# A third of the later edge gathers moved beside the node pairs through DRAM, and two PSUM evacuations moved from ScalarE to VectorE in a graph attention kernel

**Trace summary.** The page is one execution under the profiler, slowest core; times in us unless marked ns, Lnnn a source line. Parts: engine busy times, 40 slices in busy tenths (PEclk is TensorE's granted clock), DMA queues, the critical chain, the costliest instruction groups (busy, mean ns, idle before and its releaser), DMA issues.

```text
span 1556.1 us, 27452 instructions
## 1 busy us (share of the span) xinstructions
PE 1371.3 (88%) x8027; PEld 1197.2 (77%) x8027; DVE 1036.4 (67%) x3142; ACT 761.1 (49%) x2168; POOL 811.8 (52%) x749
## 2 busy tenths in 40 slices
PE   7699999999999998888898888887988797888893
PEld 5588888888888887777777777776877686767782
DVE  4688877777777785665556566665665665656684
ACT  3454555555555554544444444454554344444462
POOL 1544444344344446565656565655656465656545
PEclk9899999999999999897988897988988798989897
DMA  5887767666676642232323233333323232323211
GB/s 189 259 272 261 231 219 235 223 225 219 215 236 222 221 154 86 74 84 81 94 80 89 86 99 84 101 94 89 107 94 97 75 113 89 100 89 102 89 44 42
DMA packets 95660, 216.62 MB, mean 139 GB/s; under 512 B 29653, under 2 KB 33433, under 8 KB 95512
## 3 DMA queue, kind: packets, MB, share of 16 engines
q1 hardware_dynamic: 67096, 145.52, 28.2%
q0 software_dynamic: 28416, 69.35, 15.2%
HBM read 145.06 MB, written 77.79 MB: 143 GB/s over the span
## 4 chain that ended last, share of the span: by engine, by line
PE 69%; another core or an unknown queue 13%; issue 8%; DVE 5%; ACT 3%; DMA 1%; POOL 1%; DVEq 0%; SPq 0%; POOLq 0%; ACTq 0%
PE bank L1136 35%; PE bank L1116 21%; PE bank L1128 5%; PE bank L1149 2%; PE bank L1148 2%; PE bank L1145 1%; PE bank L1166 1%; DVE sd L846 1%; ACT area L670 1%; ACT mv_part L651 1%; DVE alpha L878 0%; PE bank L1172 0%; PE bank L1178 0%; DMA area<-bq_dram 0%
## 5 line engine op out<-in xcount | busy, mean ns | idle before, releaser
L518 POOL DMA_INDIRECT rows_in<-xrows_dram,slot x392 | 409.1, 1044 | 129.5 <-issue 101.0
L1116 PE MATMUL bank<-w_y,xT 128*128 128x256 f32 x1568 | 372.5, 384 | 24.2 <-DVEq L801 10.7
L1136 PE MATMUL bank<-w_kv,sd 128*128 128x512 f32 x1176 | 351.0, 433 | 13.8 <-issue 12.5
L1116 PEld LDWEIGHTS bank<-w_y,xT 128*128 128x128 f32 x1568 | 288.5, 192 | 58.9 <-DVE y L811 11.1
L1136 PEld LDWEIGHTS bank<-w_kv,sd 128*128 128x128 f32 x1176 | 231.8, 207 | 66.3 <-issue 27.1
L509 POOL TENSOR_TENSOR rstd<-var,half 128x4 f32<-128x4 f32 x98 | 119.6, 1220 | 284.7 <-DVE var L819 283.1
L603 ACT ACTIVATE square<-y 128x256 f32<-128x256 f32 x392 | 159.8, 409 | 182.0 <-DVE var L819 123.0
L533 POOL DMA_INDIRECT out_dram<-area,where x196 | 209.3, 1068 | 71.4 <-issue 58.4
L1136 PE MATMUL bank<-w_s,sd 128*128 128x256 f32 x1176 | 211.9, 315 | 22.5 <-issue 22.1
L1136 PE MATMUL bank<-w_q,sd 128*128 128x264 f32 x1176 | 199.9, 307 | 0.3 <-issue 0.3
L1136 PEld LDWEIGHTS bank<-w_e,e_part 128*128 128x128 f32 x1176 | 177.6, 200 | 28.1 <-issue 9.5
(11 more groups left out here) (126 smaller groups left out, 1856.0 us busy)
## 6 DMA issues: line engine op xcount, KB each, us to landing
xT<-xt_dram SPq DMA_DIRECT2D x98, 512.0 KB
out_dram<-y SPq DMA_DIRECT2D x98, 512.0 KB
eT<-et_dram SPq DMA_DIRECT2D x98, 256.0 KB
dst_all<-dst_row_dram SPq DMA_DIRECT2D x49, 256.0 KB
rows_in<-xrows_dram,slot POOLq DMA_INDIRECT x392
out_dram<-area,where POOLq DMA_INDIRECT x196
bounds<-area SPq DMA_DIRECT2D x74, 4.0 KB
area<-flag_rows_dram SPq DMA_DIRECT2D x28, 28.0 KB
```

Source lines behind the costliest of these rows:

```text
L518: nc.gpsimd.indirect_dma_start(out=rows_in[:, t % RIN, i, :], out_offset=None, in_=xrows, in_offset=bass.IndirectOffsetOnAxis(ap=slot[:, t ...
L1116: ins = nc.tensor.matmul(node_bank(p)[:, i * D:(i + 1) * D], xT[:, u % RX, c, 2 * b + i, :], w_y[:, c, :], start=(c == 0), stop=(c == KC - 1))
L1136: ins = nc.tensor.matmul(to, rows[a][:, c * P:(c + 1) * P], weights[b][:, c, :], start=(first and n == 0), stop=(last and n == len(terms) ...
```

**Starting point.**

| | us |
|---|---|
| median of 3 runs | 1547.55 |
| lowest and highest | 1539.19, 1552.91 |
| the profiled execution | 1557.84 |
| its span in the trace | 1556.1 |

**Computes.**

```python
def _L0_gnn_ref(x, edge_index, edge_attr, Wq, bq, Wk, bk, Wv, bv, We, Ws, bs):
    src, dst = (edge_index[0], edge_index[1])
    q = (x @ Wq + bq).reshape(n, H, C)
    k = (x @ Wk + bk).reshape(n, H, C)
    v = (x @ Wv + bv).reshape(n, H, C)
    e = (edge_attr @ We).reshape(-1, H, C)
    kj = k[src] + e
    alpha = jnp.einsum('ehc,ehc->eh', q[dst], kj) / jnp.sqrt(jnp.float32(C))
    amax = jax.ops.segment_max(alpha, dst, num_segments=n)
    ea = jnp.exp(alpha - amax[dst])
    denom = jax.ops.segment_sum(ea, dst, num_segments=n)
    alpha = ea / (denom[dst] + 1e-16)
    msg = (v[src] + e) * alpha[:, :, None]
    out = jax.ops.segment_sum(msg, dst, num_segments=n)
    return out.reshape(n, H * C) + (x @ Ws + bs)
x = _layernorm(x + _L0_gnn_ref(x, edge_index, edge_attr_256, ...), axis=-1)
```

**Patch.** Rows: 42 tiles (50, 53, ... 173) get their rows early. In slot n from 0 to 41 GpSimd gathers the rows of tile 50 + 3n into one of two staging places (`gather_ahead`), and one slot later SyncE stores them to a DRAM tensor `ahead`. In the slot in which GpSimd would have gathered them, SyncE loads them with two plain DMAs into `rows_in` instead. `rows_in` holds 4 tiles, and two places for staging.

Biases: the two bias matmuls go, and with them the splitting into bf16 parts. VectorE takes q and z out of PSUM and adds their biases as it does (`take_q`, `take_z`); the latter also sums each row of z. ScalarE's copies of q and z go. It squares z times 256 less the row sum, and sums the squares (`square_z`), in place of VectorE's statistics and moments. Queries get a second bank from tile 60 on, and `q` in SBUF has one place instead of two. Root, normalising and scattering come one slot later, and there is one slot more.

Start: `prepared` is signalled before the flags and columns, and TensorE waits for it at slot 0 instead of before slot -2.

The core of the diff (left out: semaphores, assertions, counts of constants, the removed functions' bodies):

```diff
-RIN = 6
-RQ, RK = 2, 2
+RIN = 4
+RQ, RK = 1, 2
...
+AHEAD, AHEAD_FROM, AHEAD_STEP = 42, 50, 3
...
+    ahead = nc.dram_tensor("ahead", [AHEAD, P, 2 * D], F32)
...
-        bias3 = sb("bias3", [P, Q + D], BF16)
+        bias_q = sb("bias_q", [P, Q])
+        bias_z = sb("bias_z", [P, D])
...
-        rows_in = sb("rows_in", [P, RIN, 2, D])
+        rows_in = sb("rows_in", [P, RIN + 2, 2, D])
+        staged = rows_in[:, RIN:]
...
+        def q_bank(t):
+            return bank[3 + t % 2 * 4 if t >= BOTH else 3][:, 0:Q]
...
-        edge_slots = range(-2, TILES + LAG + 10)
+        edge_slots = range(-2, TILES + LAG + 11)
...
+        def ahead_of(t):
+
+            n, left_over = divmod(t - AHEAD_FROM, AHEAD_STEP)
+            return n if left_over == 0 and 0 <= n < AHEAD else None
...
-            return max(0, min(s - LAG - 6, (s - SCATTER_FROM + 1) * 5 // 4, TILES))
+            return max(0, min(s - LAG - 7, (s - SCATTER_FROM + 1) * 5 // 4, TILES))
...
-                  [("query", 0)] + [("biases", n) for n in range(3)] + [("flags", 0), ("columns", 0), ("done", 0)])
+                  [("query", 0), ("done", 0), ("flags", 0), ("columns", 0)])
...
+            def store_staged(n):
+                if 0 <= n < AHEAD:
+                    sp.wait_ge(staged_in[n % 2], (n // 2 + 1) * 32)
+                    sp.dma_start(ahead.ap()[n], staged[:, n % 2].rearrange("p i d -> p (i d)")).then_inc(staged_out[n % 2], 16)
+
+            def load_rows(t):
+                n = ahead_of(t)
+                if n is not None:
+                    sp.wait_ge(turned, t - RIN + 1)
+                    sp.wait_ge(staged_out[n % 2], (n // 2 + 1) * 16)
+                    for i in range(2):
+                        sp.dma_start(rows_in[:, t % RIN, i, :],
+                                     ahead.ap()[n, :, i * D:(i + 1) * D]).then_inc(reloaded[t % RIN], 16)
...
+                store_staged(s - 1)
+                load_rows(s + RIN)
...
             def gather(t):
-                if not is_tile(t):
+                if not is_tile(t) or ahead_of(t) is not None:
                     return
...
+            def gather_ahead(n):
+                if not 0 <= n < AHEAD:
+                    return
+                t = AHEAD_FROM + n * AHEAD_STEP
+                over(pool, staged_out[n % 2], n // 2 * 16)
...
+                        out=staged[:, n % 2, i, :], out_offset=None, in_=xrows,
+                        in_offset=bass.IndirectOffsetOnAxis(ap=slot[:, t // EG, t % EG, i:i + 1], axis=0),
+                    ).then_inc(staged_in[n % 2], 16)
...
-                g = group_at(s, LAG + EG)
+                g = group_at(s, LAG + EG + 1)
...
+                    if k == 0:
+                        gather_ahead(s)
...
-            def copy_z(t):
+            def square_z(t):
...
-                nc.scalar.copy(z_sb[:, t % (2 * EG), :], z_bank(t)).then_inc(z_copied, 1)
+                act.wait_ge(z_copied, t + 1)
...
+                nc.scalar.activation(z_square[:], z_sb[:, t % (2 * EG), :], ACT.Square, bias=z_sum[:, at_col],
+                                     scale=-float(D), accum_out=z_ssq[:, at_col]).then_inc(z_squared, 1)
...
-                copy_q(s - 1)
...
-                copy_z(s - LAG)
+                square_z(s - LAG - 1)
...
-                normalise(s - LAG - 6)
+                normalise(s - LAG - 7)
...
-            act.wait_ge(prepared, 1)
...
+            def take_q(t):
                 if is_tile(t):
...
+                    dve.wait_ge(q_mm, t + 1)
+                    over(dve, prod_ready, t - RQ + 1)
+                    nc.vector.tensor_tensor(q[:, t % RQ, :], q_bank(t), bias_q[:], ALU.add).then_inc(q_copied, 1)
+
+            def take_z(t):
...
+                    dve.wait_ge(z_mm, t + 1)
...
+                    nc.vector.scalar_tensor_tensor(out=z_sb[:, t % (2 * EG), :], in0=z_bank(t), scalar=0.0, in1=bias_z[:],
+                                                   op0=ALU.add, op1=ALU.add,
+                                                   accum_out=z_sum[:, at_col]).then_inc(z_copied, 1)
...
-                nc.vector.tensor_scalar(vare[:], moments[g % 2][:, :, 1], EPS, None, ALU.add).then_inc(vare_ready, 1)
+                at_cols = slice(g % 2 * EG, (g % 2 + 1) * EG)
+                nc.vector.tensor_scalar(vare[:], z_ssq[:, at_cols], 1.0 / D ** 3, EPS, ALU.mult,
+                                        ALU.add).then_inc(vare_ready, 1)
...
-                scan, sums, den_g, norm = (group_at(s, k) for k in (5, 6, 7, LAG + 4))
+                scan, sums, den_g, norm = (group_at(s, k) for k in (5, 6, 7, LAG + 5))
+                take_q(s - 1)
...
-                spread(s - LAG)
+                take_z(s - LAG)
...
-                pe.wait_ge(gathered[t % RIN], (t // RIN + 1) * 32)
+                pe.wait_ge((gathered if ahead_of(t) is None else reloaded)[t % RIN], arrivals(t) * 32)
...
-                nc.tensor.matmul(z_bank(t), ones[:], bias3[:, Q:], start=False, stop=False)
...
-                over(pe, q_copied, t)
-                nc.tensor.matmul(q_b[:, 0:Q], ones[:], bias3[:, 0:Q], start=True, stop=False)
-                product(q_b[:, 0:Q], [a[:, 2 + t % RD, :] for a in sd], w_q, False, True).then_inc(q_mm, 1)
+                over(pe, q_copied, t - 1 if t > BOTH else t)
+                product(q_bank(t), [a[:, 2 + t % RD, :] for a in sd], w_q, True, True).then_inc(q_mm, 1)
...
-            pe.wait_ge(biased, FRONT)
-            pe.wait_ge(prepared, 1)
             for s in edge_slots:
+                if s == 0:
+                    pe.wait_ge(biased, FRONT)
+                    pe.wait_ge(prepared, 1)
```

91 lines of the change are left out of this document (34 added, 57 removed).

**Estimate beforehand.** TensorE bounds the mixed stage; in the edge stage nothing does, as GpSimd's software DMAs make signals late. 1557.8 - 7 - 11 - 161 - 6 + 3 = 1375.8, as a median 1367 us; range 1270 to 1480.

**After the run.** Change in run time: -6.7%.

The changed kernel takes **1443.06 us** (median of 4 runs, 1436.45 to 1455.31), the kernel before on the same chip 1543.37 (1534.69 to 1552.91): ratio 0.9333, 95% interval 0.9286 to 0.9379. The forecast was 1367, its range 1270 to 1480. The profiled execution, the slowest of the four, took 1455.31 us. Ratios compare fast runs, and in the four experiments biases only, rows only, plain rows, and after, root last, only two of the seven runs of the kernel before count as fast (the other five lie over 1.5% above the fastest, 1521.33), so their ratios come out higher and less certain than against the median of all seven, 1552.99 (1.000, 0.931, 0.835 and 0.885).

The account below looks back on a forecast made before the run.

Parts of the forecast that it names:

- rival C: Edge stage: rows_in four tiles deep instead of six costs half the gain, 22.8 us a group, median 1446; chance 0.08.
- What bounds the edge stage: Edge stage: no engine; TensorE's signals come 2.5 to 7 us late under GpSimd's software DMAs, costing 1.8 us a tile.
- The gathers ahead, 161 us: Edge stage: 10.33 instead of 13 DMAs a group give 20.2 us, saving 5.2 us on each of 31 groups.
- second bound: Edge stage: a line through 6.3 and 13 DMAs gives 22.6 us a group, less 1.0 for bias matmuls, 21.6.
- GpSimd's sum of 15.2 us: Edge stage: GpSimd's DMAs, issuing and root for four tiles after the change, below TensorE's 4 x 4.33.
- The bias matmuls: TensorE: dropping two saves 0.24 us a tile, 11 us in the mixed stage; undisturbed edge slot 4.57 to 4.33.
- The start, 7 us: Before slot -2: TensorE's 10.71 us idle wait for VectorE's preparation signal shrinks, between nothing and 10.7, taken as 7.
- VectorE: Edge stage: VectorE's busy time with q and z goes from 3.7 to 3.95 to 4.15 us a tile, below 4.33.
- The mixed stage: Node pairs with edge tiles: two more indirect DMAs a slot fit GpSimd's waits, costing nothing up to 0.5 us a slot.
- Rival D: Mixed stage: doubled software DMAs disturb it, 42 x 1.8 = 76 us; with B's edge stage median 1572; chance 0.05.
- A: Edge stage: the lateness goes altogether, 17.3 us a group, saving 251 us, median 1277; chance 0.22.
- B: Edge stage: stalls stay, caused by something other than software DMA count; 31 us instead of 161, median 1496; chance 0.13.

Follow-up runs that it names:

- biases only: The changed kernel without the gathers ahead and with rows_in six tiles deep: 1552.29 us, ratio 1.014.
- rows only: The kernel before with only the gathers ahead and rows_in four tiles deep: 1446.53 us, ratio 0.944.
- plain rows: The changed kernel with tiles 50 to 173 loaded by plain DMAs of consecutive rows, no gather ahead or store: 1297.07 us, ratio 0.848.
- after, root last: The changed kernel with GpSimd's root of the variance moved behind its slot's gather, scatters and gather ahead: 1374.13 us, ratio 0.897.
- unread gathers: The plain rows kernel with GpSimd also issuing each of these tiles' two gathers into a place no other engine reads: 1555.36 us, ratio 1.005.
- before with the root last: The kernel before with only GpSimd's root moved to the end of its slot, behind gather and scatters: 1428.51 us, ratio 0.920.
- near nine with the root last: The kernel before with gathers ahead for every second tile, 50 to 132, and GpSimd's root last in its slot: 1363.31 us, ratio 0.881.
- depth four: The kernel before with rows_in four tiles deep in place of six, nothing else: 1548.24 us, ratio 0.998.

**Why the prediction held, and where it was off.**

- **The number.** The measured 1443 us lies inside the range, but 6 us above the band of the forecast itself, 1323 to 1437, though the group of 22.4 us is inside its band of 18.8 to 22.5. The range holds it because it also takes in rival C. C's 1446 is the number nearest to the measurement, and its mechanism, the depth, did nothing (0.998): that is coincidence.
- **What bounds the edge stage.** Right, and now shown: plain rows and the unread gathers switch the late signals off and on (17.25 and 25.5 us a group) by the software DMAs alone. How they do it stays open.
- **The gathers ahead, 161 us.** Right in kind, mis-sized: groups went from 25.4 to 22.4 us, 94 us in all, not to 20.2. This term is 67 of the 79.5 us that the execution (1455.3) lies above the sum (1375.8). The step that failed is "if 0.511 a microsecond is what the chip digests, 10.33/0.511 = 20.2 us". There is no such fixed rate: after runs at 321/694 = 0.46 and signals are late all the same, before with the root last runs 13 in 22.0, 0.59, with a little less lateness in all (271 us of nameless waits against 299) and none over 6.2 us. The rate that the profile showed was the outcome of the stalls, and GpSimd's wait before the root was part of it. I had written "The rest, 183.4/31 = 5.9 us, is its wait for VectorE's variance", and then assumed it would shrink by itself; it stayed at 5.4. (18.8 and 5.9 also make 24.7 and not 25.4: the last 0.7 us are the gathers' own nameless and ScalarE waits in rows 6.) Only with the root last does the group come to 20.5, next to the 20.2. My second bound, the line from the end of the kernel, 21.6, was the nearest. The reading that lateness "drains when GpSimd has to wait" fell as well: with that wait cut from 135.9 to 40.0 us, the kernel before got 8% faster.
- **GpSimd's sum of 15.2 us** was 16.8: the gathers take 1.265 us each, not 1.06. VectorE's new instructions go with it: from 600 to 1200 us the gathers take 1.09 us in rows only, 1.21 in biases only. The prediction had VectorE's new work only on VectorE's own account.
- **The bias matmuls.** In the mixed stage 11.2 us a slot, as forecast: 36 slots in 402.5 us against 411.1 (11.18, 11.42), so 10.5 for 44. In the edge stage my second bound took 1.0 us a group off for them; biases only shows no gain there (a group of 25.3), since TensorE is not the bound and the longer DMAs stand against it. Also the 24 last tiles: they were to gain 6 us, and with one more slot the end was to come 3 us nearer. From tile 172 to the end of the span it took 189.1 us in place of 182.0. There only tile 173 is taken ahead, and the clock is 0.86 from tile 172 to the last (1264 to 1407 us) where it was 0.92 (1374 to 1508). These 10 us are nearly all the rest of the difference.
- **The start, 7 us**: 6.7, in part by luck. The first kv copy starts between 69.9 and 76.1 us in the seven profiles with the old start and between 65.9 and 73.4 in the seven with the new one, 72.5 and 68.4 on average: about 4 us. TensorE's longest wait there was cut from 10.71 to 6.26 us, not below 5; the rest comes from shorter waits behind it (from its end to the first w_kv 23.7 us before, 21.5 after).
- **VectorE**: 507/124 = 4.09 us a tile, inside 3.95 to 4.15. The running sum took nothing extra: the add for z is 0.413 us on average, in place of 0.421 for the statistics, with an accumulator read of 0.078 beside the next instruction. Its wait for q at the head of the slot is there (102 us nameless), though, and holds what I had listed behind it.
- **The mixed stage**: DMA share 0.84 (forecast 0.82), TensorE full. The gathers ahead fit in GpSimd's waits, as argued. Rival D fell.
- **The signs that failed**: 5.60 us a tile, not about 5.1; clock 0.92, not above 0.93; nameless waits larger, not under half; the wait before the root hardly shorter (5.4 us a group, 5.9 before). They all say what the size says, that the lateness thinned out less than the count.
- **The rivals.** A is what happens at five DMAs a group (plain rows), and near nine with the root last (TensorE full); at 10.3 its argument that GpSimd's sum fits into 17.3 was not enough. B fell (plain rows and the unread gathers). C fell (depth four: no change).

**What to carry to other kernels.**

When signals arrive late with no releaser named, count the indirect DMAs that GpSimd issues, and test the suspicion by adding some that nobody reads. Look at what stands behind each wait on the engine that issues them: moving a once-a-group wait behind the slot's DMAs gave at least as much as taking a fifth of these DMAs away, and the two nearly add up (0.920 and 0.944 alone, 0.877 together). A rate read off a stalled stage is a result of the stalls and not a capacity.

**What was not expected of the hardware.**

- 8 gathers a group that no other engine waits for raised a kernel from 1297 to 1555 us, and let ScalarE take a finished product of TensorE 10.0 us late (955.80 us in its timeline); beside 131 GB/s of plain transfers there was one nameless wait of 2.7 us in 414 us.
- Beside many software DMAs TensorE stands even between two matmuls of one product, where the program has no wait (0.89 us at 702.40 in the kernel after); in the mixed stage and in the clean stretch of plain rows it never does.
- An indirect DMA takes 0.97 us on GpSimd as the median of the gathers before and 1.7 to 2.2 us beside certain instructions of VectorE; with an add from PSUM in the place of the statistics the longest went from 1.73 to 2.22, and the long ones end 0.8 to 0.9 us behind e_part's subtraction before and behind z's add after.
- GpSimd may stand for 7.8 us in each group without cost where the DMAs are few.
